# Slots of chosen tokens in four column groups, a router bank of its own, and attention transposes emptied by ScalarE

**Profile.** How to read it: one execution, slowest core, us unless ns; L and a number is a source line. 1 busy time by engine, 2 the same in 40 slices (tenths; PEclk the granted TensorE clock), 3 DMA queues, 4 the chain that set the end, 5 groups by cost and what they waited for, 6 DMA issues and landing times. The chain is left out here.

```text
span 2130.0 us, 30316 instructions
## 1 busy us (share of the span) xinstructions
PE 1744.8 (82%) x10569; PEld 837.0 (39%) x10570; DVE 1278.8 (60%) x2189; ACT 936.2 (44%) x1708; POOL 450.0 (21%) x467
## 2 busy tenths in 40 slices
PE   5899698399999999999997851999057996259997
PEld 3466454022222222222223640677034663146654
DVE  5344344788999998999951450666684554470221
ACT  3423166077777777777774210444243332102110
POOL 4200044710000000000001435333752001020443
PEclk8899899599999999999999975999579998657999
DMA  4000068712111221112104016121200003310452
GB/s 133 1 1 2 16 210 297 157 23 50 36 37 36 54 54 36 37 36 53 20 1 172 1 49 235 55 64 57 76 10 1 2 2 120 130 31 11 102 135 30
DMA packets 114592, 137.07 MB, mean 64 GB/s; under 512 B 16672, under 2 KB 90656, under 8 KB 114208
## 3 DMA queue, kind: packets, MB, share of 16 engines
q1 hardware_dynamic: 99632, 113.47, 19.3%
q0 software_dynamic: 9216, 16.79, 3.4%
q10 hardware_dynamic: 5616, 5.11, 0.7%
HBM read 78.31 MB, written 56.89 MB: 63 GB/s over the span
## 5 line engine op out<-in xcount | busy, mean ns | idle before, releaser
L984 DVE TENSOR_REDUCE sa_mhalf<-sa_a 128x2 f32<-128x1024 f32 x512 | 602.4, 1221 | 63.9 <-PE sa_a L1093 60.9
L1071 ACT ACTIVATE sa_e<-sa_b 128x512 f32<-128x512 f32 x1024 | 532.0, 602 | 207.2 <-PE sa_b L1120 203.0
L1120 PE MATMUL sa_b<-sa_q,sa_k 112*128 112x512 bf16 x1024 | 310.7, 385 | 3.8 <-ACT sa_e L1071 3.8
L1130 PE MATMUL sa_ops<-sa_e,sa_v 128*17 128x512 f32 x2048 | 270.3, 599 | 6.6 <-ACT sa_e L1071 1.3
L1093 PE MATMUL sa_a<-sa_k,sa_q 48*128 48x512 bf16 x1024 | 176.7, 398 | 44.2 <-DMA sa_k<-k_parts 24.9
L1120 PEld LDWEIGHTS sa_b<-sa_q,sa_k 112*128 112x128 bf16 x1024 | 83.9, 97 | 278.9 <-ACT sa_e L1071 231.6
L1245 POOL TENSOR_TENSOR ao_var<-ao_mv,x_eps_pow 128x4 f32<-128x4 f32 x8 | 1.6, 202 | 762.0 <-DVE ao_mv L1314 762.0
L213 DVE TENSOR_REDUCE xa_mx<-xa_rows 128x16 f32<-128x1024 f32 x64 | 78.3, 1224 | 98.6 <-PE xa_rows L445 98.6
L1093 PEld LDWEIGHTS sa_a<-sa_k,sa_q 48*128 48x128 bf16 x1024 | 43.9, 93 | 193.6 <-DVE sa_mhalf L984 78.8
L360 ACT ACTIVATE xa_pT<-xa_cols 128x1024 f32<-128x1024 f32 x64 | 62.1, 1022 | 84.9 <-PE xa_cols L477 84.9
L2475 DVE TENSOR_TENSOR sw_hT<-sw_p,sw_act 128x512 f32<-128x512 f32 x32 | 22.1, 692 | 102.0 <-PE sw_p L2420 102.0
(11 more groups left out here) (326 smaller groups left out, 2735.3 us busy)
## 6 DMA issues: line engine op xcount, KB each, us to landing
k_parts<-sp_kpart SPq DMA_DIRECT2D x96, 128.0 KB, 1.8
sa_q<-q_parts SPq DMA_DIRECT2D x64, 192.0 KB, 5.2
sa_k<-k_parts SPq DMA_DIRECT2D x64, 192.0 KB, 5.6
tc_w<-in_L_ffn_W SPq DMA_DIRECT2D x24, 512.0 KB, 6.5
q_parts<-sp_qpart SPq DMA_DIRECT2D x16, 384.0 KB, 3.1
expert_in<-ao_zero SPq DMA_DIRECT2D x1, 4992.0 KB, 23.1
expert_out<-ex_xb ACTq DMA_DIRECT2D x39, 128.0 KB, 1.7
v_groups<-sp_vt SPq DMA_DIRECT2D x8, 544.0 KB, 4.0
```

The costliest lines, as they stand in the source:

```text
L984: nc.vector.tensor_reduce(mhalf[par][:, half, head:head + PAIRED + 1:PAIRED, t], aps[at][:], axis=X, op=ALU.max).then_inc(a_used, 1)
L1071: nc.scalar.activation(ex[kt % 2][:, head], bps[(2 * (2 * s + qc) + i) % 3][:], ACT.Exp, scale=SCALE).then_inc(exp_done, 1)
L1120: nc.tensor.matmul(bps[(2 * (2 * s + qc) + i) % 3][:], ks[s][:, head, kt * P:(kt + 1) * P], qs[s][:, head, qc * CW:(qc + 1) * CW], start=T ...
L1130: last = nc.tensor.matmul(ops[32 * head:32 * head + VW], vs[s][:, kt, head], ex[kt % 2][:, head], start=(kt == 0), stop=(kt == KT - 1))
```

**Timings so far.**

- time, median of 3 runs: 2141.88 us (2141.66 to 2144.35)
- the profiled execution's own time: 2131.64 us
- its span in the profile: 2130.0 us
- PE busy: 1744.8 us (82%)
- DVE busy: 1278.8 us (60%)
- ACT busy: 936.2 us (44%)
- POOL busy: 450.0 us (21%)

**Task.**

```python
# self-attention of layer 0: 16 heads of 16
scores = jnp.einsum('bhqd,bhkd->bhqk', q, k) / np.float32(np.sqrt(hd))
scores = scores * scale[..., None]
aw = jax.nn.softmax(scores, axis=-1)
out = jnp.einsum('bhqk,bhkd->bhqd', aw, v).transpose(0, 2, 1, 3).reshape(b, s, d)
# attention output and router
gate = jax.nn.sigmoid(out @ gate_w + gate_b)
attn = out * gate @ out_w
x = _ln(src + attn, n1_g, n1_b)
logits = xr @ moe_gate_w + moe_gate_b
top_v, top_i = jax.lax.top_k(logits, 2)
# layer 1: each of 8 experts chooses its 512 tokens
scores = (x_flat @ Wg.T).T
top_vals, token_idx = jax.lax.top_k(scores, capacity)
token_w = jax.nn.softmax(top_vals, axis=-1)
xg = x_flat[token_idx]
```

**Patch.** In self-attention the transposes of the maxima and of the output move from the maxima's ring to the score ring. ScalarE copies them out; GpSimd then splits the maxima into two bf16 parts and normalizes the output (a power of -1 and a product). The maxima's transpose moves from key tile 2 to key tile 3, the output's from 4 to 5. In the attention output the router's logits get a bank, the transposed attention goes through one bank in two halves, and the order of the tasks in a step changes. In the choice of tokens slot matmuls go by turns to four groups of 32 output rows, which the second matmul adds up; the subtraction of the maximum moves from the first to the last digit.

```diff
 # self_attention
+    MAX_AT, OUT_AT = 3 * GH + 1, 5 * GH + 1
...
+                def split_max(a):
+                    pool.wait_ge(b_used, max_use(a) + 1)
...
+                    nc.gpsimd.tensor_copy(negm[:, 0], neg[:]).then_inc(negm_hi, 1)
+                    pool.wait_ge(negm_hi, a + 1)
+                    nc.gpsimd.tensor_tensor(negm[:, 1], neg[:], negm[:, 0], ALU.subtract).then_inc(negm_lo, 1)
...
+                def normalize(n):
...
+                    pool.wait_ge(b_used, out_use(n) + 1)
+                    nc.gpsimd.tensor_tensor(rden[:], view[:, :, :, DK], minus_one[:], ALU.pow).then_inc(rden_made, 1)
+                    pool.wait_ge(rden_made, n)
+                    nc.gpsimd.tensor_tensor(attn[...], view[:, :, :, 0:DK], bc(rden[:], 3, [P, CT, GH, DK]),
+                                            ALU.mult).then_inc(normalized, 1)
...
-                    nc.vector.tensor_scalar(negm[:, 0], src, -1.0, None, ALU.mult).then_inc(negm_hi, 1)
...
-                    made = nc.vector.reciprocal(rden[:], view[:, :, :, DK])
...
 # ScalarE
+                def keep_max(a):
...
+                    nc.scalar.activation(neg[:], bps[use % 3][0:GH * CT, 0:P], ACT.Copy, scale=-1.0).then_inc(b_used, 1)
+                def keep_rows(n):
...
+                    nc.scalar.activation(o_rows[:], bps[use % 3][:], ACT.Copy).then_inc(b_used, 1)
...
+                            if i == MAX_AT and n + 1 < UNITS:
+                                keep_max(n + 1)
+                            if i == OUT_AT and n >= 1:
+                                keep_rows(n)
...
+                keep_rows(UNITS)
 # TensorE
+                def fill(use):
+                    if use >= 3:
+                        pe.wait_ge(b_used, use - 2)
...
                             scores(n, GH * kt, s, turn, qc)
...
+                            if GH * kt + 1 == MAX_AT and n + 1 < UNITS:
+                                transpose_max(n + 1)
+                            if GH * kt + 1 == OUT_AT and n >= 1:
+                                transpose_out(n)
                             scores(n, GH * kt + 1, s, turn, qc)
                             if kt:
                                 weigh_values(n, kt - 1, s, turn)
...
-                            if kt == 2 and n + 1 < UNITS:
-                                transpose_max(n + 1, base + offset, (base + offset) % 2)
...
-                            if kt == 4:
-                                transpose_out(n, base + offset, (base + offset) % 2)
...
 # attention_out
-        tps, gps, yps, xps = (ps(n, [P, HALVES, CW]) for n in ("tps", "gps", "yps", "xps"))
+        gps, yps, xps = (ps(n, [P, HALVES, CW]) for n in ("gps", "yps", "xps"))
+        tps, lps = ps("tps", [P, CW]), ps("lps", [P, CW])
...
-                steps((lambda c: evacuate_outT(c) if c else None, 3), (evacuate_xrT, -1), (gate, 2))
+                steps((first_half, 3), (biased_gate, 2), (evacuate_xrT, -1), (second_half, 3))
...
-                steps((residual, 0), (moments, 0), (apply_gate, 1), (route, -2), (normalize, 0))
+                steps((residual, 0), (apply_gate, 1), (moments, 0), (route, -2), (normalize, 0))
...
                 def transpose_xr(c):
                     pe.wait_ge(xr_ready, c + 1)
                     if c >= 1:
-                        pe.wait_ge(lg_ready, c)
+                        pe.wait_ge(xrT_ready, c)
...
                 def route(c):
                     pe.wait_ge(xrT_ready, c + 1)
+                    if c >= 1:
+                        pe.wait_ge(lg_ready, c)
...
-                steps((project, 0), (transpose_attention, 3), (route, -2), (transpose_xr, -1), (gate, 2))
+                steps((project, 0), (first_half, 3), (route, -2), (gate, 2), (transpose_xr, -1), (second_half, 3))
...
 # choose_tokens
-        got = [sb(f"got{i}", [LOW, 3, HIGH], bf16) for i in range(2)]
+        got = [sb(f"got{i}", [P, 3, HIGH], bf16) for i in range(2)]
...
                     for t in range(TILES):
-                        last = nc.tensor.matmul(slots[n % 2][0:LOW, 0:values * HIGH], hot[e][:, :, t],
+                        rows = t % (P // LOW) * LOW
+                        last = nc.tensor.matmul(slots[n % 2][rows:rows + LOW, 0:values * HIGH], hot[e][:, :, t],
                                                 (ids if values == 2 else shares)[e][:, :, :, t].rearrange("p v a -> p (v a)"),
-                                                start=(t == 0), stop=(t == TILES - 1))
+                                                start=(t < P // LOW), stop=(t >= TILES - P // LOW))
...
-                    if i == 0:
+                    if i == STEPS - 1:
                         dve.wait_ge(best_ready, 1)
...
-                        note(nc.vector.tensor_copy(place[:, 3 * LOW:4 * LOW], k["ident"][0:LOW, 0:LOW]))
+                        note(nc.vector.memset(place[:], 0.0))
+                    if 3 <= i < 3 + P // LOW:
+                        rows = slice((i - 3) * LOW, (i - 2) * LOW)
+                        note(nc.vector.tensor_copy(place[rows, 3 * LOW:4 * LOW], k["ident"][rows, rows]))
```

More of the change, by code:

```diff
@@ L861, in self_attention, with a_use, b_use @@
     MAX_ROWS = ((slice(KROWS, KROWS + MROWS), LOW), (slice(0, MROWS), HIGH))
[L863 to L866, removed]
-    def max_use(a):
[L869 to L873, removed]
+    MAX_AT, OUT_AT = 3 * GH + 1, 5 * GH + 1
+    def a_use(a, k):
+        return TILE_MAXIMA * a + k
+    def b_use(n, i):
+        maxima = n + (1 if i >= MAX_AT and n + 1 < UNITS else 0)
+        outputs = max(n - 1, 0) + (1 if i >= OUT_AT and n >= 1 else 0)
+        return 1 + GH * KT * n + i + maxima + outputs
+    def max_use(a):
+        return 0 if a == 0 else b_use(a - 1, MAX_AT) - 1
     def out_use(n):
-        if n >= UNITS - 2:
-            return first_use(n) + (5 if n == UNITS - 2 else 0)
-        return first_use(n) + 11
+        return b_use(n, OUT_AT) - 1 if n < UNITS else b_use(n - 1, GH * KT)
     with ExitStack() as ctx:
@@ L890, in self_attention @@
         negm = sb("negm", [GH * CT, MROWS, P], bf16)
-        o_sb = sb("o", [P, CW])
-        rden = sb("rden", [P, CT, GH])
+        o_sb, o_rows = sb("o", [P, CW]), sb("o_rows", [P, CW])
+        neg = sb("neg", [GH * CT, P])
+        rden, minus_one = sb("rden", [P, CT, GH]), sb("minus_one", [P, CT, GH])
         n2b = sb("n2b", [P, D])
@@ L901, in self_attention @@
         out_cleared = sem("out_cleared")
-        ones_made, b_scores, exp_done, pv_done = sem("ones_made"), sem("b_scores"), sem("exp_done"), sem("pv_done")
+        ones_made, b_filled, b_used, pv_done = sem("ones_made"), sem("b_filled"), sem("b_used"), sem("pv_done")
         a_filled, a_used = sem("a_filled"), sem("a_used")
-        negm_hi, m_stored, m_loaded = sem("negm_hi"), sem("m_stored"), sem("m_loaded")
-        o_evacuated, rden_made = sem("o_evacuated"), sem("rden_made")
+        negm_hi, negm_lo, m_stored, m_loaded = sem("negm_hi"), sem("negm_lo"), sem("m_stored"), sem("m_loaded")
+        constant_made = sem("constant_made")
+        o_evacuated, rden_made, normalized = sem("o_evacuated"), sem("rden_made"), sem("normalized")
         def groups(body):
@@ L935, in pass_max @@
                 def pass_max(a, s, qc):
-                    sp.wait_ge(a_used, max_use(a) + 1)
+                    sp.wait_ge(negm_lo, a + 1)
                     sp.dma_start(m_dram[ds(a, 1)].rearrange("a r c q -> (a c) r q"), negm[:]).then_inc(m_stored, 16)
@@ L961, in _ @@
             def _(pool):
+                nc.gpsimd.memset(minus_one[:], -1.0).then_inc(constant_made, 1)
+                pool.wait_ge(constant_made, 1)
                 for s in range(1, SETS):
@@ L971, in _ @@
                         pool.wait_ge(ones_made, 2 * s + i + 1)
-                pool.wait_ge(n2b_loaded, 16)
[L973 to L976, removed]
+                def split_max(a):
+                    pool.wait_ge(b_used, max_use(a) + 1)
+                    if a >= 1:
+                        pool.wait_ge(m_stored, 16 * a)
+                    nc.gpsimd.tensor_copy(negm[:, 0], neg[:]).then_inc(negm_hi, 1)
+                    pool.wait_ge(negm_hi, a + 1)
+                    nc.gpsimd.tensor_tensor(negm[:, 1], neg[:], negm[:, 0], ALU.subtract).then_inc(negm_lo, 1)
+                    pool.wait_ge(negm_lo, a + 1)
@@ new lines, in normalize @@
+                def normalize(n):
+                    view = o_rows[:].rearrange("p (t h x) -> p t h x", t=CT, h=GH)
+                    g, qc = (n - 1) // 2, (n - 1) % 2
+                    rows = 2 * CT * (g // 4) + CT * qc
+                    pool.wait_ge(b_used, out_use(n) + 1)
+                    nc.gpsimd.tensor_tensor(rden[:], view[:, :, :, DK], minus_one[:], ALU.pow).then_inc(rden_made, 1)
+                    pool.wait_ge(rden_made, n)
+                    nc.gpsimd.tensor_tensor(attn[:, rows:rows + CT, GH * DK * (g % 4):GH * DK * (g % 4 + 1)].rearrange(
+                                                "p t (h d) -> p t h d", h=GH),
```

(164 more changed lines are left out.)

25 lines of the change are left out of this document (3 added, 22 removed).

**After the run.** The kernel now needs 2.4% less time.

The kernel after takes 2090.78 us (2086.15 to 2094.56, median of 4 runs) against 2142.48 us in the same comparison: 51.7 us less, a ratio of 0.9757 with a 95% interval of 0.9732 to 0.9781. The traced execution has a span of 2084.5 us; that of before had 2130.0 us.

The account below looks back on a forecast made before the run. It took three stages, each ordered by TensorE's program, as the bound: 14 us (choice of tokens) + 9 (attention output) + 5 (self-attention) = 28 us less, so 2114 us, between 2102 and 2130.

Parts of the forecast that it names:

- three stages: Choice of tokens, attention output and self-attention, each ordered by TensorE's program: gains of 14, 9 and net 5 us.
- the attention output: TensorE's 1.36 us wait for VectorE's logits goes with their own bank, over six or seven steps: about 9 us.
- the weights: Choice of tokens: the shares' 256 slot matmuls overlap in four column groups, 45 ns each instead of 91: about 11 us.
- self-attention: Transposes freed by ScalarE: 0.3 us per unit over 31 units, 9 us, against 4 us at the end; net 5 us.
- the 3 us for the numbers of tokens: Choice of tokens: the ids' slot matmuls in four groups give only 3 us, as VectorE's one-hot masks nearly fill that period.
- The prediction's rival: Self-attention: scores wait 0.5 us twice in each of 31 units, 31 us; part of a 2168 us case; slower had 0.05.

**Why the prediction missed.**

It forecast 2114 us, 28 us less, in a range of 2102 to 2130 us. The kernel takes 2090.8 us, 51.7 us less. The direction was right in all three stages. The terms for the attention output, for the weights and for self-attention were too small, the 3 us for the numbers of tokens did not show, and one term was not there.

**The main cause of the outcome** is that four chains got shorter, each on the path to the end: the attention output by 16.6 us (127.2 to 110.6), the placing of weights by 15.1 us (28.4 to 13.3), self-attention by 8.7 us (12.5 less in its units, 3.8 more at its end) and the digits by 7.3 us (91.0 to 83.7). That is 47.7 us. The interval of the ratio allows 47 to 57 us. The two traced executions differ by 45.5 us, as the numbers of tokens took 2.2 us more in that of after and other stretches shifted by less than 2 us each. That of before took 2131.6 us, 10 us under its median, and lacks a stand of ScalarE that every other trace has (below). The kernel before took 2137.2 to 2142.5 us in three comparisons, so the last few of the 51.7 us are not put down to any step.

**The step that failed most: a wait priced as idle time alone.** The prediction took 1.36 us of TensorE's wait for VectorE's logits in each step of the attention output, 9 us in all. That much idle time did go: 8.5 us over the stage (25.0 to 16.4 us). But in those steps TensorE was granted 0.87 of its clock, and without the wait 1.00, and its busy time for the same matmuls fell by another 8.1 us (102.2 to 94.1 us). A steady step went from 13.57 to 10.45 us: 1.36 us of idle time and 1.76 us of busy time, 12.21 to 10.45 us, the gate above all. In the new kernel with the gate moved back behind the transpose the stage took 109.8 us; with the old wait for the logits put back as well, it took 123.7 us. Two neighbouring steps of that run had the same 1.79 us of idle time; one ran at 1.00 and took 12.31 us, the other at 0.88 and took 13.90 us. The granted clock stood at 1.00 or at 0.50 (2.4 or 1.2 GHz), and fell behind gaps in the stream of matmuls, though not behind every gap. The Trainium skill, page "TensorE: Matmul & The Clock Gate", section "Part 1: The HAM clock gate", says of this gate that "the default state is throttled, and activity releases the throttle"; the trace of the kernel before agrees, with 0.50 in the gate's first 2.9 us behind the gap and 1.00 again by the projection. The row that told it stood in that same trace: eight gate matmuls of one shape took 5.29 us in the steady step, where in two earlier steps they took 3.67 us, behind gaps of 1.81 and 2.08 us that left the clock at 1.00. Why one gap lowers the clock and another does not is open.

**The bank was credited with what other work in between does as well.** The prediction gave the gain to the logits' own bank. With the logits back in the shared tile and the new order, the kernel took 2092.3 us and the stage 111.6 us: the gate, 3.5 us, runs between the logits and the transpose and hides VectorE. With the bank and the old order it took 2092.6 us and 109.8 us. Either removes the wait; both together, at 110.6 us, give the stage no more.

**A term that was left out: the late maximum.** The prediction had nothing for the subtraction that moves from the first digit to the last. In the kernel before VectorE waited 6.86 us for it, since GpSimd's reduction over partitions, 0.40 us long, came 10.4 us behind GpSimd's instruction before it; and each digit needs the one before. This change alone made the old kernel 7.3 us faster (2139.71 to 2132.36 us).

**The slots: right mechanism, sizes off.** The prediction took 45 ns for a matmul in four groups, and 11 us for the weights. It was 31 ns, and 15.1 us. With one group put back into the new kernel, the weights' stretch took 28.7 us again and the kernel 2105.7 us. A faster clock is not the cause: in the new kernel 32 matmuls for the weights took 1.00 us at a granted clock of 0.50 and at 1.00. The Trainium skill, page "TensorEngine Tiling (Array Packing)", section "Theoretical Speedup", gives up to four times for a small dimension of at most 32; the traces show 2.9 times (91 to 31 ns). The 3 us for the numbers of tokens did not show: ScalarE stands 8 to 11 us in that stretch, with one group and with four, and the stretch took 25 to 27 us with either. In the traced execution of the kernel before, and in that one alone, this stand was missing, so that trace makes the stretch look 2 us shorter before than after.

**Self-attention: sound, a little small.** A gain of 9 us in the units against 4 us at the end was forecast; 12.5 and 3.8 us were measured. The unit got 0.40 us shorter instead of 0.3 (22.24 to 21.84 us): 0.24 us at the maxima's key tile and 0.15 us at the output's. The prediction's rival, that the extra tile in the score ring makes scores wait for one more exponential, does not show: the key tiles with a transpose take 0.3 and 0.5 us more than a plain one of about 2.6 us, which is about the 0.25 and 0.49 us that the transposes themselves hold TensorE. With the new self-attention alone the old kernel took 2131.5 us beside 2139.7 us, and its next stage stayed at 126.5 us against 127.2 us.

**What to carry to other kernels.**

Price a gap in TensorE's stream twice, as idle time and at the granted clock of the work behind it: compare how long the same matmul takes in the stage and elsewhere in the trace. A wait for a reader that is only late was removed here by other work put between as well as by another bank. Give every hunk of a change a row of its own: one that moves a single line can lift a wait off a serial chain.

**What the runs showed of the hardware that was not expected.**

- The same idle gap of 1.79 us left the granted clock at 1.00 in one step and went with 0.88 in the next, with 1.59 us more busy time.
- Small matmuls in four column groups did not follow the clock: 32 with 48 moving columns took 1.00 us at a granted clock of 0.50 and at 1.00.
- GpSimd's reduction over partitions lasted 0.40 us but started 9.4 to 10.4 us after the instruction before it, in all eight traces; the profile names no releaser.
- ScalarE stood for 7.8 to 10.7 us and VectorE for 7.6 to 11.9 us ("remote") while the tokens' numbers were placed, in seven traces of eight, and TensorE issued its matmuls in bits meanwhile. The cause stays open.
- GpSimd's power took 2.90 us on 16 columns and 1.02 us on four.
